# A three-stage sequence kernel (state-space layers, expert feed-forward, attention): operands of the norms' Newton steps, place of the attention weights' low parts, and order of the setup

**Profile.** One profiled execution on the slowest core, in us unless ns is written; L12 is line 12 of the kernel. 1 busy time (PEld: TensorE's weight loads), 2 busy tenths in 40 slices (PEclk: granted clock), 3 DMA queues, 4 the chain that ended last, 5 costly groups with the idle time before them and its releaser, 6 DMA issues. The chain is left out here.

```text
span 422.9 us, 6129 instructions; the slowest of 8 cores (417.3 to 422.9 us)
## 1 busy us (share of the span) xinstructions
PE 333.7 (79%) x2020; PEld 253.1 (60%) x2020; DVE 302.0 (71%) x729; ACT 237.3 (56%) x481; POOL 175.7 (42%) x143
## 2 busy tenths in 40 slices
PE   8949778778787865586797679769776987789996
PEld 7827434544463443335797679636444666689995
DVE  3666799869976999977767657564668473767652
ACT  1266975587449745413258645545685665535552
POOL 1036599457835884502346437501100000325554
PEclk9977899888987996888699889955999769989999
DMA  7100102100210020002000000000000000000000
GB/s 171 65 0 0 38 9 67 37 1 0 75 33 7 0 75 0 2 0 94 2 0 2 0 2 0 1 2 0 3 2 0 2 2 2 2 2 1 14 2 12
DMA packets 4305, 7.64 MB, mean 18 GB/s; under 512 B 425, under 2 KB 2089, under 8 KB 4274
## 3 DMA queue, kind: packets, MB, share of 16 engines
q1 hardware_dynamic: 4274, 7.25, 6.2%
HBM read 6.99 MB, written 0.26 MB: 17 GB/s over the span
## 5 line engine op out<-in xcount | busy, mean ns | idle before, releaser
L948 POOL TENSOR_TENSOR hidden_lo<-hidden,hidden_hi 128x512 fp32r<-128x512 f32 x44 | 57.1, 1299 | 139.5 <-ACT hidden_hi L927 139.5
L657 POOL TENSOR_TENSOR drive_then_state<-dtu,b_rows 128x1024 f32<-128x1024 f32 x31 | 73.2, 2367 | 66.3 <-ACT b_rows L620 65.3
L666 DVE TENSOR_TENSOR_SCAN drive_then_state<-bank,drive_then_state 128x256 f32<-128x256 f32 x128 | 82.5, 704 | 13.7 <-ACT bank L630 13.7
L610 PE MATMUL bank<-state_c,ident 128*128 128x512 f32 x128 | 69.1, 663 | 0.0
L630 ACT ACTIVATE bank<-dt,a_neg 128x256 f32<-128x256 f32 x128 | 55.2, 466 | 24.7 <-DVE drive_then_state L666 24.3
L587 PE MATMUL bank<-bc_split,row_select 128*128 128x256 f32 x128 | 42.0, 425 | 27.0 <-DVE state_c L675 22.5
L939 DVE TENSOR_TENSOR silu_gate<-silu_gate,bank 128x512 f32<-128x512 f32 x44 | 30.2, 685 | 33.2 <-ACT silu_gate L922 33.2
L865 PE MATMUL bank<-ffn_xT_hi,ffn_w_hi 128*128 128x256 f32 x176 | 53.5, 304 | 0.0
L587 PEld LDWEIGHTS bank<-bc_split,row_select 128*128 128x128 f32 x128 | 23.7, 214 | 49.4 <-DVE state_c L675 27.7
L927 ACT ACTIVATE hidden_hi<-hidden 128x512 fp32r<-128x512 f32 x44 | 27.8, 631 | 45.0 <-PE bank L884 38.4
L866 PE MATMUL bank<-ffn_xT_hi,ffn_w_lo 128*128 128x256 f32 x176 | 51.9, 295 | 0.0
(11 more groups left out here) (204 smaller groups left out, 642.5 us busy)
## 6 DMA issues: line engine op xcount, KB each, us to landing
ffn_w_raw<-in_wffn SPq DMA_DIRECT2D x11, 384.0 KB, 3.2
w_in<-in_win SPq DMA_DIRECT2D x2, 256.0 KB, 3.8
probs<-in_wqk SPq DMA_DIRECT2D x1, 512.0 KB, 3.2
row_params<-in_rows SPq DMA_DIRECT2D x1, 396.0 KB
stream<-in_x SPq DMA_DIRECT2D x2, 128.0 KB, 3.5
w_out<-in_wout SPq DMA_DIRECT2D x1, 256.0 KB
probs<-in_rel SPq DMA_DIRECT2D x1, 256.0 KB, 3.5
out_x<-stream SPq DMA_DIRECT2D x2, 128.0 KB, 1.8
```

The lines of the kernel that those rows point to most:

```text
L610: m = e.matmul(Y[:], ident[:], hc[:, g % 2, i, :], start=(j == 0 and i == 0), stop=(j == PAIRS - 1 and i == 1))
L657: e.tensor_tensor(pair[:, :, :, 1:], over_n, over_h, ALU.mult).then_inc(drive_done, 1)
L666: m = e.tensor_tensor_scan(row[:, 1:], DECAY[i][:, hh * C:(hh + 1) * C], row[:, 1:], start, ALU.mult, ALU.add)
L948: e.tensor_tensor(hl[:, g % 2, :], hf[:, g % 3, :], f32(hh_[:, g % 2, :]), ALU.subtract).then_inc(lo_done, 1)
```

**Timings so far.**

| what | value |
|---|---|
| device time, three runs, median (lowest to highest) | 427.76 us (422.58 to 431.36) |
| profiled execution, its own time / span of its slowest core | 424.72 us / 422.9 us |
| spans of the eight cores | 417.3 to 422.9 us |
| busy share of TensorE / VectorE / ScalarE / GpSimd | 79% / 71% / 56% / 42% |
| mean granted TensorE clock of core 0 | 0.875 |
| granted clock in 0 to 24 / 28 to 36 / 40 to 44 us | 1.00 / 0.50 / 1.00 |
| 28 to 180 us: VectorE / TensorE / GpSimd busy | 132.0 / 114.8 / 102.6 us of 152 |
| VectorE, integer shift in ffn_ln, 128x2, three of them | 1.5 us, mean 510 ns |
| VectorE, one product in ffn_ln, 128x2 (act form) | 1.7 us |
| VectorE, halved variance in att_ln, 128x2, two | 0.9 us, mean 469 ns |
| VectorE, subtraction for w_qk_lo / w_v_lo / scaling of b_q | 2.0 / 0.3 / 1.2 us |
| VectorE, setup: copies for row_select, expert_select, mixed_select | 0.36 / 0.35 / 1.00 us |
| GpSimd, products of 128x1024 in the scan's drive | 2367 ns each |
| TensorE waits for the first norm of attention (ffn_normed) | 4.5 us |

**Reference program.**

```python
x = x + mamba(layernorm(x))        # 2 layers, 16 states, 256 inner channels; h = layer_norm(h)*w + b, x = h + residual
x = x + ffn(layernorm(x))          # 8 experts, top 2, hidden width 344
x = x + attention(layernorm(x))    # 16 heads, causal, ALiBi bias
x = x + ffn(layernorm(x))          # the same weights once more

...
def _layernorm(x, axis=-1, eps=1e-05):
    m = jnp.mean(x, axis=axis, keepdims=True)
    v = jnp.var(x, axis=axis, keepdims=True)
    return (x - m) / jnp.sqrt(v + eps)
def _mamba_layer(x, in_w, cw, cb, xp_w, dt_w, dt_b, A_log, Dskip, out_w):
    ...
    def step(h, inp):
        dt_t, B_t, C_t, u_t = inp
        dA = jnp.exp(dt_t[:, :, None] * A)
        h = dA * h + (dt_t * u_t)[:, :, None] * B_t[:, None, :]
        y = jnp.einsum('bdn,bn->bd', h, C_t)
        return (h, y)
    ...
```

**Modification.** Three things change. First, the norms: the halved variance is no longer kept; each Newton step is now three operations that begin again from the variance, `(var + eps) * y`, `* y * 0.5`, `(.. - 1.5) * y`, instead of two with two results carried side by side. The guess y and the halved variance of most calls live in spare columns of a PSUM bank (bank 7 for the norms behind the state-space units, bank 6 for three of the feed-forward calls and one of attention); the calls with None, and the two first norms, keep them in SBUF. ScalarE's guess reads the variance itself, with eps as a bias from the parameters, and waits for the two products that read the same bank; the bank is given back only after the norm is finished. Second, the two subtractions that give the low parts of the attention weights go from VectorE (piece 10) to GpSimd (piece 9), and the scaling of b_q to ScalarE. Third, the setup: eight idle products instead of twenty ahead of the first data, tap rows ahead of the first transpose, the selection matrices ahead of the taps on VectorE, the second layer's taps ahead of the split of B and C, and two idle products after the first dt product and after each of the first three row copies (AHEAD = 3).

```diff
--- before.py
+++ after.py
-PAR = offsets(cw=L * H * KC, cb=L * H, alog=L * H * NS, dskip=L * H, xp=L * H * (R + 2 * NS), ws=E_, iota=E_, minus_lo=2,
+PAR = offsets(cw=L * H * KC, cb=L * H, alog=L * H * NS, dskip=L * H, xp=L * H * (R + 2 * NS), ws=E_, iota=E_, minus_lo=2, eps=1,
               bq=GROUPS, bk=GROUPS)
...
-
-    def __init__(self, name, sb, sem, calls, applies=True):
-
-        self.calls, self.applies = calls, applies
+
+    def __init__(self, name, sb, sem, calls, eps, homes=None, applies=True):
+
+        self.calls, self.eps, self.applies = calls, eps, applies
         self.st = sb(name + "_bn", [P, SC, 6])
         self.mv = sb(name + "_mean_var", [P, SC, 2])
-        self.half = sb(name + "_half_var", [P, SC])
-        self.hy, self.h2 = sb(name + "_half_var_y", [P, SC]), sb(name + "_half_var_y2", [P, SC])
+        self.hy, self.h2 = sb(name + "_var_y", [P, SC]), sb(name + "_half_var_y2", [P, SC])
         self.r = sb(name + "_rstd", [P, SC])
+        own = sb(name + "_guess", [P, 2 * SC]) if homes is None or None in homes else None
+        self.homes = [own[:] if home is None else home for home in homes or (None,) * len(calls)]
         self.done, self.guessed = sem(name + "_done"), sem(name + "_guessed")
 
     def steps(self, call):
-        return self.HALF + (3 if self.calls[call] == "act" else 2 + 3 * self.NEWTON)
+        return 2 * SC + (3 if self.calls[call] == "act" else 3 + 3 * self.NEWTON)
 
     def base(self, call):
         return sum(self.steps(n) + (SC if self.applies else 0) for n in range(call))
@@ -144,39 +144,42 @@
             e.wait_ge(self.done, base + s + 1)
             e.bn_aggr(self.mv[:, s, :], self.st[:, s, :]).then_inc(self.done, 1)
         e.wait_ge(self.done, base + 2 * SC)
-        e.tensor_scalar(self.half[:], self.mv[:, :, 1], EPS, 0.5, ALU.add, ALU.mult).then_inc(self.done, 1)
 
     def act_guess(self, e, call):
 
-        n = 2 * self.calls[:call].count("act")
-        e.wait_ge(self.done, self.base(call) + self.HALF)
-        e.activation(self.r[:], self.half[:], ACT.Ln, scale=2.0).then_inc(self.guessed, 1)
+        n, guess = 2 * self.calls[:call].count("act"), self.homes[call][:, 0:SC]
+        e.wait_ge(self.done, self.base(call) + 2 * SC)
+        e.activation(guess, self.mv[:, :, 1], ACT.Ln, bias=self.eps).then_inc(self.guessed, 1)
         e.wait_ge(self.guessed, n + 1)
-        e.activation(self.r[:], self.r[:], ACT.Exp, scale=-0.5).then_inc(self.guessed, 1)
+        e.activation(guess, guess, ACT.Exp, scale=-0.5).then_inc(self.guessed, 1)
 
     def finish(self, e, call):
-        n = self.base(call) + self.HALF
+        n = self.base(call) + 2 * SC
+        y, half = self.homes[call][:, 0:SC], self.homes[call][:, SC:2 * SC]
+        var = self.mv[:, :, 1]
         if self.calls[call] == "act":
             e.wait_ge(self.guessed, 2 * self.calls[:call + 1].count("act"))
-            e.scalar_tensor_tensor(self.hy[:], self.half[:], -1.0, self.r[:], ALU.mult, ALU.mult).then_inc(self.done, 1)
+            e.wait_ge(self.done, n)
+            e.scalar_tensor_tensor(self.hy[:], var, EPS, y, ALU.add, ALU.mult).then_inc(self.done, 1)
             e.wait_ge(self.done, n + 1)
-            e.tensor_mul(self.h2[:], self.hy[:], self.r[:]).then_inc(self.done, 1)
+            e.scalar_tensor_tensor(self.h2[:], self.hy[:], -0.5, y, ALU.mult, ALU.mult).then_inc(self.done, 1)
             e.wait_ge(self.done, n + 2)
-            e.scalar_tensor_tensor(self.r[:], self.h2[:], 1.5, self.r[:], ALU.add, ALU.mult).then_inc(self.done, 1)
+            e.scalar_tensor_tensor(self.r[:], self.h2[:], 1.5, y, ALU.add, ALU.mult).then_inc(self.done, 1)
             return
-        bits = lambda tile: tile[:].bitcast(I32)
         e.wait_ge(self.done, n)
-        e.tensor_scalar(bits(self.h2), bits(self.half), 1, None, ALU.logical_shift_right).then_inc(self.done, 1)
+        e.tensor_scalar(half, var, EPS, 0.5, ALU.add, ALU.mult).then_inc(self.done, 1)
         e.wait_ge(self.done, n + 1)
-        e.tensor_scalar(bits(self.r), bits(self.h2), -1, self.GUESS, ALU.mult, ALU.add).then_inc(self.done, 1)
+        e.tensor_scalar(half.bitcast(I32), half.bitcast(I32), 1, None, ALU.logical_shift_right).then_inc(self.done, 1)
         e.wait_ge(self.done, n + 2)
-        e.tensor_mul(self.hy[:], self.half[:], self.r[:]).then_inc(self.done, 1)
+        e.tensor_scalar(y.bitcast(I32), half.bitcast(I32), -1, self.GUESS, ALU.mult, ALU.add).then_inc(self.done, 1)
         for step in range(self.NEWTON):
-            e.wait_ge(self.done, n + 3 + 3 * step)
-            e.tensor_mul(self.h2[:], self.hy[:], self.r[:]).then_inc(self.done, 1)
-            e.wait_ge(self.done, n + 4 + 3 * step)
-            for v in (self.r, self.hy) if step < self.NEWTON - 1 else (self.r,):
-                e.scalar_tensor_tensor(v[:], self.h2[:], 1.5, v[:], ALU.subtract, ALU.mult).then_inc(self.done, 1)
+            at = n + 3 + 3 * step
+            e.wait_ge(self.done, at)
+            e.scalar_tensor_tensor(self.hy[:], var, EPS, y, ALU.add, ALU.mult).then_inc(self.done, 1)
+            e.wait_ge(self.done, at + 1)
+            e.scalar_tensor_tensor(self.h2[:], self.hy[:], 0.5, y, ALU.mult, ALU.mult).then_inc(self.done, 1)
+            e.wait_ge(self.done, at + 2)
+            e.scalar_tensor_tensor(y if step < self.NEWTON - 1 else self.r[:], self.h2[:], 1.5, y, ALU.subtract, ALU.mult).then_inc(self.done, 1)
...
-                   (3, "dve_route_a", 1), (3.5, "dve_route_b", 1), (8, "dve_cc", 1), (10, "dve_att_weights"),),
+                   (3, "dve_route_a", 1), (3.5, "dve_route_b", 1), (8, "dve_cc", 1),),
...
+        ("f", 0): ((0, "pool_v_zero"), (9, "pool_att_weights"), (10, "pool_mask", 0, 4),
                    (10, "pool_mask", 4, 4),),
...
+        eps = param("eps", 1)
+        stats_home = lambda n: banks[n][:, C:C + 2 * SC]
...
-        ffn_ln = LayerNorm("ffn_ln", sb, sem, ("act",) + ("newton",) * 3)
+        ffn_ln = LayerNorm("ffn_ln", sb, sem, ("act",) + ("newton",) * 3, eps, (stats_home(6), stats_home(6), None, stats_home(6)))
...
-            ln_in = LayerNorm("ln_in", sbm, sem, ("newton",) * CH)
-            ln_out = LayerNorm("ln_out", sbm, sem, ("act",) * UNITS, False)
+            ln_in = LayerNorm("ln_in", sbm, sem, ("newton",) * CH, eps)
+            ln_out = LayerNorm("ln_out", sbm, sem, ("act",) * UNITS, eps, (stats_home(7),) * UNITS, False)
...
-            att_ln = LayerNorm("att_ln", sba, sem, ("newton",) * CH)
+            att_ln = LayerNorm("att_ln", sba, sem, ("newton",) * CH, eps, (stats_home(6), None))
...
-            "xp": lambda k: (bclo_done, k + 1), "dt": lambda k: (dt_done, k + 1), "out": lambda k: (tmp_done, SC * (k + 1)),
+            "xp": lambda k: (bclo_done, k + 1), "dt": lambda k: (dt_done, k + 1), "out": lambda k: (stream_done, SC * (k + 1)),
...
         def act_post_guess(e, k):
+
+            e.wait_ge(tmp_done, SC * (k + 1))
             ln_out.act_guess(e, k)
 
...
         def act_ffn_guess(e, t):
+
+            e.wait_ge(sz_done, UNITS)
             ffn_ln.act_guess(e, t)
...
             e.wait_ge(ld_att, 16 * ATT_LOADS)
             e.activation(qkh[:], raw_qk, ACT.Copy).then_inc(att_hi, 1)
             e.activation(vh[:], raw_v, ACT.Copy).then_inc(att_hi, 1)
-
-        def dve_att_weights(e):
+            e.activation(bqs[:], bq, ACT.Copy, scale=DH ** -0.5).then_inc(att_setup, 1)
+
+        def pool_att_weights(e):
             e.wait_ge(att_hi, 2)
             e.tensor_tensor(qkl[:], raw_qk, f32(qkh[:]), ALU.subtract).then_inc(att_setup, 1)
             e.tensor_tensor(vl[:], raw_v, f32(vh[:]), ALU.subtract).then_inc(att_setup, 1)
-            e.tensor_scalar(bqs[:], bq, DH ** -0.5, None, ALU.mult).then_inc(att_setup, 1)
 
...
@@ -1326,11 +1335,11 @@
         def _(e):
             h = Steps(PLACES["pe"], steps)
             e.wait_ge(set_dve, 1)
-            pe_idle(e, 20)
+            pe_idle(e, 8)
             e.wait_ge(ld_ident, 16)
-            pe_xT(e, 0)
             e.wait_ge(ld_par, 16)
             pe_tap_rows(e, 0)
+            pe_xT(e, 0)
             e.wait_ge(ld_win, 16)
             pe_z(e, 0)
             pe_in(e, 0)
@@ -1339,11 +1348,13 @@
             e.wait_ge(ld_b, 16 * B_LOADS)
             e.wait_ge(set_dve, SET_DVE)
             pe_dt(e, 0)
+            pe_idle(e, 2)
             e.wait_ge(taps_done, L * H)
             for g in range(AHEAD):
                 pe_rep_b(e, g)
                 if g == 0:
                     pe_rep_c(e, 0)
+                pe_idle(e, 2)
             for g in range(UNITS * PAIRS):
                 k, j = divmod(g, PAIRS)
                 if g + AHEAD <= LAST_G:
@@ -1432,25 +1443,24 @@
             e.memset(f32(id2[64:P, :]), 0.0).then_inc(set_dve, 1)
             e.memset(f32(bc[64:P]), 0.0).then_inc(set_dve, 1)
             dve_ln_in(e, 0)
-            e.wait_ge(ld_win, 16)
-            dve_taps(e, 0)
             e.wait_ge(ld_ident, 16)
-            for r in (0, 32):
```

(31 more changed lines are left out.)

**Outcome.** The edit saved 4.3% of the run time.

The changed kernel takes 408.07 us (median of four runs, 407.21 to 408.77), the kernel before beside it 428.34 us: the ratio is 0.957 (95% interval 0.947 to 0.967). The forecast was 418.0 us with a range of 411 to 426. In the profiled execution the median core went from 420.9 us (both dies) to 403.7 us.

A forecast was written before the change was run, and what follows sets the result against it. The setup was taken as a lone TensorE and VectorE chain, with VectorE or TensorE setting the pace at the norms; 5.3 + 1.5 + 2.5 + 1.5 + 0.5 - 1.5 = 9.8 us off 427.76 gave 418.0 us, range 411 to 426.

The forecast's parts named there:

- the norms' term: Norms inside stages: operands in PSUM free VectorE from GpSimd holds; 2.5 plus 1.5 us gained, 1.5 us subtracted.
- 2.5 us behind the units: Norms behind the state-space units: halved variance at undisturbed time saves 3.8 us, of which 2.5 counts.
- 1.5 us in the other norms: Other norms, attention's among them: about 4 us of holds go, of which 1.5 counts.
- subtracted 1.5 for longer chains: Integer-guess norms: two more dependent steps and a PSUM access each, 0.5 us per norm, about 1.5 us on the path.
- 3.8 plus about 4 us: Held time expected to vanish: 3.8 us behind the state-space units, about 4 us in the other norms.
- 5.3 us of head start: Setup: eight idle products and selection matrices first let the taps start near 8.5 instead of 13.8 us.
- 1.5 from a kept clock: Second chunk's input products: later idle products may hold the clock, 6.34 against 3.62 us; about 1.5 of 2.7 reaches the end.
- The weights: Attention weights: moving 3.5 us of preparation off VectorE gives 0.5 us.
- The way to the other side: Setup: fewer idle products let the clock fall early, losing the head start and about 4 us: 432 us; slower 0.04.

**Why the forecast fell short.**

The forecast said 9.8 us from 427.76; measured were 20.3 us (428.34 to 408.07). Its direction was right, and so was its main mechanism, that operations of the norms are held by GpSimd and that an operand in PSUM frees them; the term for it was far too small. Below, a core is called undisturbed if its granted clock was only ever 0.50 or 1.00 of full speed; when the kernels below were measured, most cores had 0.81 instead of 1.00 for long stretches (called the lower clock).

**The main cause.** The norms' operands in PSUM give about 9 us (7 to 11), about half of the gain. With the same kernel but these operands in SBUF, two undisturbed cores had a median of 413.0 us against 402 to 403, cores at the lower clock 415.7 against 407.2; against a kernel that differs besides in the attention weights, on the same chip, it was 413.0 to 403.8 and 415.7 to 408.5. In the kernel before, a VectorE operation on 128x2 values, 0.16 us of work, was held until the GpSimd operation beside it had ended. The timeline of before, core 3, VectorE and GpSimd, shows one held through four GpSimd operations:

```profile
196.53 1.28 POOL L948 TENSOR_TENSOR hidden_lo<-hidden,hidden_hi 128x512 fp32r<-128x512 f32 x1 [23.26 <-ACT hidden_hi L927]
...
196.63 3.03 DVE L169 TENSOR_SCALAR ffn_ln_half_var_y<-ffn_ln_half_var 128x2 int32<-128x2 int32 x1
...
197.75 0.52 POOL L988 MEMSET v_padded<- 128x512 f32 x1
...
198.21 0.20 POOL L989 MEMSET v_padded<- 128x64 f32 x1
198.30 1.34 POOL L990 MEMSET v_padded<- 128x1472 f32 x1
```

The shift runs from 196.63 to 199.66, and the last memset ends at 199.64. In the changed kernel, core 3, the same shift with its operands in PSUM runs inside that GpSimd operation:

```profile
183.90 1.26 POOL L957 TENSOR_TENSOR hidden_lo<-hidden,hidden_hi 128x512 fp32r<-128x512 f32 x1 [23.73 <-ACT hidden_hi L936]
...
184.07 0.17 DVE L172 TENSOR_SCALAR bank<-bank 128x2 int32<-128x2 int32 x1
```

All the norms' tiny steps take 0.17 us or less there. The Trainium skill, page "SBUF — State Buffer", section "Who interferes with whom", says that a VectorE instruction with two SBUF inputs contends with a GpSimd instruction that reads SBUF, that whichever comes second blocks until the first is finished, and that one with at most one SBUF input does not contend, outside what the page calls the two-port modes. The traces agree for operations with two SBUF inputs (held to within 0.03 us of GpSimd's end) and for those with one of the two in PSUM (157 ns). They differ in one point: the shift above was not released when the operation before it on GpSimd ended, but only after three more. And more than half of the held time before, 6.9 of 12.2 us, was on operations with a single SBUF tensor input, the halved variance and the shift; whether they ran in a two-port mode the traces do not show.

**Step that failed: the size of the norms' term.** The forecast took 2.5 us behind the units, 1.5 us in the other norms, and subtracted 1.5 for longer chains: 2.5 us net. Measured are about 9. Three things were wrong with it.

- The held time was undercounted. Summed over all norm statistics of a core, what an operation took above an undisturbed one of its shape is 12.2 us in the median core before, and 0 after. The forecast had 3.8 plus about 4 us. It took a few groups of operations and left out others that were held as well; in the one core that it read the full sum is 11.5 us. That this was only one core matters less: the long shift took 1.19 us there, and 3.0 us on five of eight cores.
- It was discounted by half, as if VectorE had slack around the norms. That VectorE has little there is in part argued: TensorE itself waits for the normalised values. In the kernel before, TensorE stands idle 4.9 us ahead of four transposes of the second layer's input and 4.5 us ahead of those of attention:

```profile
L1024 PE MATMUL bank<-ident,ffn_normed 128*128 128x128 f32 x4 | 1.4, 448 | 4.5 <-DVE ffn_normed L184 4.5
...
L472 PE MATMUL bank<-ident,mamba_stream 128*128 128x128 f32 x4 | 0.9, 302 | 4.9 <-DVE mamba_stream L724 4.9
```

after the change it is 2.8 and 3.4 us:

```profile
L1033 PE MATMUL bank<-ident,ffn_normed 128*128 128x128 f32 x4 | 1.1, 374 | 3.4 <-DVE ffn_normed L187 3.4
...
L477 PE MATMUL bank<-ident,mamba_stream 128*128 128x128 f32 x4 | 0.9, 300 | 2.8 <-DVE mamba_stream L731 2.8
```

- The subtraction was too large. It charged each norm that starts from an integer guess 0.5 us for two more steps and PSUM accesses. A product with one operand in PSUM takes 157 ns, no more than the 160 with all in SBUF, and the first norm, which stays in SBUF, went from 2.09 us (3.83 to 5.92) to 2.33 (3.97 to 6.30), 0.24 us more.

**Not foreseen: holds moved on.** About 5 of the 12 us came back on the operations that apply the norm (5.0 us in the median core, where before they lost nothing), which still have all operands in SBUF: the two that follow the first feed-forward norm took 0.60 us before and 2.15 after. Over the whole kernel the held time of VectorE (operations that end just behind the end of a GpSimd operation, and what they took above their shortest form) fell from 19 to 11 us, by 8 us.

**The setup: right in sum, in part by luck.** The forecast had 5.3 us of head start and 1.5 from a kept clock. Measured with the new setup alone, on undisturbed cores, were 6.5 us at the end. The first term was too large and the second somewhat too small, so that the sum fits is in part luck. The forecast put the end of the shortened idle products at 5.7 us, as a share of the time of the old ones; they ended at 7.65, because the first products of the program come at half pace. This cost nothing, as VectorE is busy with the selection matrices until 8.65 us, and the taps start then (8.5 was forecast). Of the head start 4.1 to 4.7 us came: the taps start 5.1 us earlier, but TensorE, which by then does the tap rows first, has its transpose and ScalarE's copy still ahead, and the input products start 4.1 us earlier. The late idle products hold TensorE at 2.4 GHz through 20 to 36 us (1.00 where it was 0.50 in 32 to 36), the second chunk's input products take 3.72 us instead of 6.34, and pair 3 is 7.6 us ahead instead of 4.7. Without these idle products 2.5 us at pair 3 are lost, and the end of undisturbed cores moves by 1 to 3 us, which holds the forecast's 1.5. On cores at the lower clock it moves by 5 to 6 us (413.5 against 408.5 and 407.2); this the forecast did not have.

**The weights: small, as forecast.** 0.5 us was forecast for taking 3.5 us of subtractions and a held scaling from VectorE; with them put back, undisturbed cores ended 0.7 us later (403.8 against 403.1), which is within their spread, so the term is not resolved.

**The way to the other side** was that fewer idle products at the start let the clock fall. It did not: with eight of them the clock records of core 4 show 1.00 from 6.8 us, where they begin, to 37.5 us.

**What stays open.** The median cores of the two traces are about 17 us apart (420.9 and 403.7); the measured times differ by 20.3. The time is that of the slowest core, which varies: the kernel before took 422.58 to 431.36 us in its four runs, and the 95% interval of the ratio, 0.947 to 0.967, stands for 14 to 23 us. Whether the other 3 us are more than this spread is not settled. Nor is it why the operands are worth about 9 us when only 6 us of held time separates the two kernels (16.7 and 10.8 us over all of VectorE). The clock may carry a part. By the clock records TensorE was at 0.50 for 96 to 106 us in the eight cores before and for 62 to 93 us in those after, and in both kernels the cores with less of it tend to end earlier: after the change, 397.6 us with 62 us of it and 406.8 us with 93. The two undisturbed cores of the kernel with the operands in SBUF had 94.5 us of it. But no run held the clock fixed, so which is cause and which is effect is not shown.

**What to carry to other kernels.**

Look for tiny operations whose mean is far above that of undisturbed ones while GpSimd works, sum all of them, over more than one core, and count that time in full when a transpose or another engine waits for the result. Putting one operand of each into PSUM removed the hold at no cost that the traces show (157 ns against 160), but the next operation with all operands in SBUF inherits part of it, so the whole chain up to the next wait has to be looked at. A few idle products in a stage where TensorE only waits held its clock here; how much of what they win reaches the end differed from core to core, 1 to 3 us on undisturbed cores and 5 to 6 us on the others.

**What the runs showed of the hardware.**

- One VectorE operation on two values per partition was held through four GpSimd operations in a row, 3.03 us, memsets among them; GpSimd's next operations went ahead of it.
- An operand in PSUM freed VectorE operations of 128x2 values from the hold whether they had one tensor input or two: 128 to 169 ns while a GpSimd operation ran from before their start to after their end. Of the 12.2 us of such holds per core, 5.0 came back on the next operations that had everything in SBUF.
- The operations of the program's first idle products started 0.43 us apart up to about 6 us, and 0.22 us apart after that, with twenty of these products as with eight.
- Beside the two levels of the first two traces (0.50 and 1.00 of 2.4 GHz) the records of the experiments show a third, 0.81, on some cores at a time, in place of 1.00. Two products took 1.23 us at it and 1.02 at 1.00. In one execution of the whole change core 6, with a mean clock of 0.859, took 404.8 us and core 2, at 0.911, 403.1. In all six kept traces that have it, neighbours (0 and 1, 2 and 3, 4 and 5, 6 and 7) got it together or not at all, while another pair of the same die could keep 1.00: with the norms' operands in SBUF cores 6 and 7 had it from 112 us on, and cores 4 and 5 never. It came in every changed kernel on the experiments' two chips; of the kernel before 6 of 112 cores' records there have a mean clock below 0.86. What brings it was not found.
